# GRU step of a four-stage block: the reset gate's product alone and first, the update gate's sigmoid taken in rows before it is turned

**Trace summary.** One profiled execution on the slowest core, in us unless ns is written; L12 is line 12 of the kernel. 1 busy time (PEld: TensorE's weight loads), 2 busy tenths in 40 slices (PEclk: granted clock), 3 DMA queues, 4 the chain that ended last, 5 costly groups with the idle time before them and its releaser, 6 DMA issues.

```text
span 483.7 us, 18726 instructions; the slowest of 8 cores (473.2 to 483.7 us)
## 1 busy us (share of the span) xinstructions
PE 355.6 (74%) x8412; PEld 271.5 (56%) x8412; DVE 237.0 (49%) x991; ACT 150.8 (31%) x602; POOL 28.7 (6%) x42
## 2 busy tenths in 40 slices
PE   3055999777799999888887666666666666666664
PEld 2012434433679899787576555555555555555553
DVE  3464443654433334331455655555555555555554
ACT  1002235366323223412232332333323323323332
POOL 8200000000011001120000000000000000000000
PEclk9555557979999999998899999999999999999998
DMA  2423619996000000000000000000000000000000
GB/s 69 118 80 91 210 57 281 332 283 193 1 1 1 2 1 1 1 1 0 3 5 4 3 4 5 4 4 4 4 4 5 4 3 4 5 3 4 5 4 24
DMA packets 12294, 22.12 MB, mean 46 GB/s; under 512 B 2450, under 2 KB 9590, under 8 KB 11958
## 3 DMA queue, kind: packets, MB, share of 16 engines
q1 hardware_dynamic: 11904, 20.82, 14.0%
q10 hardware_dynamic: 310, 0.10, 0.1%
HBM read 19.43 MB, written 1.44 MB: 43 GB/s over the span
## 4 chain that ended last, share of the span: by engine, by line
DVE 19%; PE 19%; ACT 11%; issue 3%; DVEq 0%
PE ps L1739 18%; DVE work L1824 7%; ACT work L1788 5%; ACT work L1790 5%; DVE work L1833 5%; DVE work L1825 5%; DVE work L1827 2%; PE ps L1730 1%; PE ps L1779 0%; DVE gi L1809 0%; DVE work L1840 0%; PE ps L1736 0%; DVEq L1723 0%; DVE ps L1819 0%
## 5 line engine op out<-in xcount | busy, mean ns | idle before, releaser
L1739 PE MATMUL ps<-w_hh,work 128*2 128x128 f32 (+1 forms) x4096 | 108.0, 246 | 72.8 <-DVE work L1833 72.8
L1739 PEld LDWEIGHTS ps<-w_hh,work 128*2 128x2 f32 x4096 | 82.6, 85 | 98.1 <-DVE work L1833 96.5
L1739 PE MATMUL ps<-gi,ident 128*2 128x64 f32 (+1 forms) x3072 | 80.3, 237 | 0.8 <-DVE ps L1819 0.8
L1786 ACT ACTIVATE work<-work 128x4 f32<-128x4 f32 x128 | 26.5, 207 | 163.5 <-DVE work L1824 163.5
L1824 DVE STREAM_TRANSPOSE work<-ps 128x64 f32<-128x64 f32 x128 | 32.3, 252 | 68.2 <-PE ps L1739 68.0
L1739 PEld LDWEIGHTS ps<-gi,ident 128*2 128x2 f32 x3072 | 62.0, 85 | 2.4 <-DVE ps L1819 1.2
L1833 DVE TENSOR_TENSOR_SCAN work<-work 128x12 f32<-128x12 f32 x128 | 23.4, 183 | 35.2 <-ACT work L1790 35.2
L1822 DVE STREAM_TRANSPOSE work<-ps 128x64 f32<-128x64 f32 x128 | 35.9, 280 | 0.7 <-PE ps L1739 0.7
L1825 DVE STREAM_TRANSPOSE work<-ps 128x64 f32<-128x64 f32 x128 | 33.6, 262 | 0.0
L904 DVE TENSOR_REDUCE cols<-ps 128x2 f32<-128x512 f32 x32 | 21.2, 688 | 24.5 <-PE ps L401 24.0
L401 PE MATMUL ps<-ring 75*128 75x256 bf16 x64 | 18.5, 413 | 18.5 <-DMA ring<-k_scratch 17.2
(11 more groups left out here) (188 smaller groups left out, 417.1 us busy)
## 6 DMA issues: line engine op xcount, KB each, us to landing
big<-in_L_cond_qkv_w SPq DMA_DIRECT2D x1, 6144.0 KB, 24.4
ring<-in_L_cond_out_w SPq DMA_DIRECT2D x1, 2048.0 KB, 29.3
ring<-in_L_cond_ffn_w SPq DMA_DIRECT2D x2, 1024.0 KB, 23.0
cond_w<-in_L_cond_ada_w SPq DMA_DIRECT2D x1, 1536.0 KB, 6.9
ring<-q_scratch SPq DMA_DIRECT2D x4, 288.0 KB
ring<-k_scratch SPq DMA_DIRECT2D x4, 288.0 KB
k_scratch<-work SPq DMA_DIRECT2D x4, 192.0 KB, 6.3
w_qkv<-in_L_cond_W_qkv SPq DMA_DIRECT2D x1, 768.0 KB, 7.6
```

The source lines that it names most:

```text
L1739: return nc.tensor.matmul(m.ps[SLAB * j:SLAB * j + B, g + t % 2, 0:w.free_size()], state, w, tile_position=(0, SLAB * j), skip_group_check ...
L1786: nc.scalar.activation(rz.rearrange("p (c s) -> p c s", s=2)[:, :, 1], r_cols[:, 0:COLS], ACT.Sigmoid).then_inc(pair_s, 1)
```

**Starting point.**

- median of 3 runs (lowest, highest): 486.89 us (485.93, 487.45)
- span of the profiled execution, slowest core: 483.7 us (cores: 473.2 to 483.7)
- granted TensorE clock from 250 us to 475 us: 1.00
- busy, whole span: PE, DVE, ACT: 355.6, 237.0, 150.8 us
- one GRU step, from one first product to the next (402.15 to 404.05 us): 1.90 us
- L1825 DVE, hidden half turned: 262 ns each
- L1827 DVE, update gate turned: 208 ns each
- L1788 ACT, update sigmoid: 207 ns each
- L1790 ACT, tanh: 208 ns each
- chain from 400 to 405 us: PE L1739 39.7%, DVE L1824 15.2%, L1833 11.6%, L1825 11.0%, ACT L1788 8.3%, L1790 7.8%, issue 6.6%, DVE L1827 3.5%

**Reference program.**

```python
x = x + L0(x, cond)          # three attention stages, x is [16, 128, 256]
x = x + L1(x, cond)
x = x + L2(x, cond)
def cell(h, xt):             # L3: one step; 128 of them, one after the other
    gi = xt @ W_ih + b_ih
    gh = h @ W_hh + b_hh
    i_r, i_z, i_n = split(gi, 3);  h_r, h_z, h_n = split(gh, 3)
    r = sigmoid(i_r + h_r)
    z = sigmoid(i_z + h_z)
    n = tanh(i_n + r * h_n)
    return (1 - z) * n + z * h
x = x + scan(cell, h0=cond, x over time)
```

**Modification.** The state's products come in three groups of 64 columns: reset, hidden, update, each with its own semaphore; the hidden share gets a bank of its own, and the injected input of n moves into the upper half of the update gate's bank. ScalarE reads the update gate's bank in rows (128x64) and takes its sigmoid there, and VectorE turns the result between the first and the last scan, straight into the scan's operand.

```diff
--- before.py
+++ after.py
@@ -1693,29 +1693,30 @@
     gi = m.gi[:].rearrange("p h (j g f) -> p h j g f", j=QUADS, g=4)
     x3T = m.x3T[:].rearrange("p k (h n) -> p k h n", h=HALVES)
     states = w.take((N + 2) * STRIDE)
-    r_cols, z_cols = w.take(UNITS), w.take(UNITS)
+    r_cols, z_rows = w.take(UNITS), w.take(UNITS)
     halves = w.take(2 * UNITS)
     rz = w.take(2 * COLS)
-    z3 = w.take(3 * COLS)
+    z3 = w.take(3 * UNITS)
     npre = w.take(2 * COLS)
     res = w.take(B * D)
-    names = ("gru_bias gru_gi_ps gru_later_ps gru_gi gru_zeroed gru_first gru_injected gru_rn_ps gru_z_ps gru_ni_turned "
-             "gru_r_turned gru_z_turned gru_r_and_hidden gru_n_and_z gru_npre gru_state gru_back_ps gru_summed gru_stored").split()
-    (bias_s, gi_ps, later_ps, gi_s, zeroed, set_s, injected, rn_ps, z_ps, ni_turned,
-     r_turned, z_turned, pair_s, nz_s, npre_s, state_s, back_ps, summed, stored) = [sem(x) for x in names]
-
-    RH, Z, NI, GI, LATER = 0, 2, 4, 4, 6
+    names = ("gru_bias gru_gi_ps gru_later_ps gru_gi gru_zeroed gru_first gru_injected gru_r_ps gru_h_ps gru_z_ps gru_ni_turned "
+             "gru_r_turned gru_z_rows gru_z_turned gru_r_and_hidden gru_n gru_npre gru_state gru_back_ps gru_summed gru_stored").split()
+    (bias_s, gi_ps, later_ps, gi_s, zeroed, set_s, injected, r_ps, h_ps, z_ps, ni_turned,
+     r_turned, z_rows_s, z_turned, pair_s, n_s, npre_s, state_s, back_ps, summed, stored) = [sem(x) for x in names]
+
+    R, HID, Z, GI, LATER = 0, 2, 4, 4, 6
     GATES = ((0, 2 * D), (2 * D, 3 * D))
     PIECES = 3 * D // P
     piece = lambda i: m.ps[:, LATER + i // 4, i % 4 * P:(i % 4 + 1) * P]
     bank = lambda g, t: m.ps[:, g + t % 2, 0:UNITS]
-    hidden = lambda t: m.ps[:, RH + t % 2, UNITS:2 * UNITS]
+    added = lambda t: m.ps[:, Z + t % 2, UNITS:2 * UNITS]
 
     spread = lambda v: v.rearrange("p (c k) -> p k c", k=KT)
+    z_cols = z3.rearrange("p (c k s) -> p k c s", k=KT, s=3)[:, :, :, 2]
     half = lambda s: halves.rearrange("p (c k s) -> p k c s", k=KT, s=2)[:, :, :, s]
 
     w_quads = m.w_hh[:].rearrange("p k (g j f) -> p k j g f", g=3, j=QUADS)
-    w_rh, w_z = w_quads[:, :, :, 0:3:2], w_quads[:, :, :, 1]
+    w_r, w_z, w_h = w_quads[:, :, :, 0], w_quads[:, :, :, 1], w_quads[:, :, :, 2]
 
     triples = lambda t: states[:, STRIDE * (t + 1):STRIDE * (t + 1) + 3 * COLS]
     triple = lambda t: triples(t).rearrange("p (c s) -> p c s", s=3)
@@ -1745,17 +1746,19 @@
                 if at == 0:
                     pe.wait_ge(gi_s, 2 if h == 0 else 2 + PIECES)
                 if t >= 2:
-                    pe.wait_ge(z_turned, t - 1)
-                for g, f in ((RH, slice(0, 2)), (Z, 2), (NI, 3)):
+                    pe.wait_ge(z_rows_s, t - 1)
+                for g, f in ((R, 0), (HID, 1), (Z, slice(2, 4))):
                     for j in range(QUADS):
-                        mm = product(g, t, j, m.ident[:, at::STEPS], gi[:, h, j, f], start=True, stop=(g == NI))
+                        mm = product(g, t, j, m.ident[:, at::STEPS], gi[:, h, j, f], start=True, stop=False)
                 mm.then_inc(injected, 1)
 
             def gates(t):
                 if t > 0:
                     pe.wait_ge(state_s, t)
                 state = triple(t).rearrange("p (b k) s -> p k b s", k=KT)
-                for g, w_g, done in ((RH, w_rh, rn_ps), (Z, w_z, z_ps)):
+                for g, w_g, done in ((R, w_r, r_ps), (HID, w_h, h_ps), (Z, w_z, z_ps)):
+                    if g == Z:
+                        pe.wait_ge(ni_turned, t + 1)
                     for k in range(KT):
                         for j in range(QUADS):
                             mm = product(g, t, j, state[:, k, :, 1], w_g[:, k, j], start=False, stop=(k == KT - 1))
@@ -1776,7 +1779,7 @@
             every = states.rearrange("p (t s) -> p t s", s=STRIDE)
             for b in range(B):
                 for k in range(KT):
-                    mm = nc.tensor.transpose(m.ps[:, RH + b, k * P:(k + 1) * P], every[:, 2:N + 2, 3 * (KT * b + k) + 1], m.ident[:])
+                    mm = nc.tensor.transpose(m.ps[:, R + b, k * P:(k + 1) * P], every[:, 2:N + 2, 3 * (KT * b + k) + 1], m.ident[:])
                 mm.then_inc(back_ps, 1)
 
         @block.scalar
@@ -1784,11 +1787,13 @@
             for t in range(N):
                 act.wait_ge(r_turned, t + 1)
                 nc.scalar.activation(rz.rearrange("p (c s) -> p c s", s=2)[:, :, 1], r_cols[:, 0:COLS], ACT.Sigmoid).then_inc(pair_s, 1)
-                act.wait_ge(z_turned, t + 1)
-                nc.scalar.activation(z3.rearrange("p (c s) -> p c s", s=3)[:, :, 2], z_cols[:, 0:COLS], ACT.Sigmoid).then_inc(nz_s, 1)
+                act.wait_ge(z_ps, t + 1)
+                if t > 0:
+                    act.wait_ge(z_turned, t)
+                nc.scalar.activation(z_rows, bank(Z, t), ACT.Sigmoid).then_inc(z_rows_s, 1)
                 act.wait_ge(npre_s, t + 1)
                 nc.scalar.activation(triple(t)[:, :, 0:3:2], npre.rearrange("p (c s) -> p c s", s=2)[:, :, 1:2].broadcast_to([P, COLS, 2]),
-                                     ACT.Tanh).then_inc(nz_s, 1)
+                                     ACT.Tanh).then_inc(n_s, 1)
 
         @block.vector
         def _(dve):
@@ -1798,10 +1803,10 @@
             v.memset(states[:, 0:2 * STRIDE], 0.0).then_inc(bias_s, 1)
             dve.wait_ge(bias_s, 2)
             dve.wait_ge(m.gru_loaded, 16 * 7)
-            v.memset(z3.rearrange("p (c s) -> p c s", s=3)[:, :, 1], -1.0)
+            v.memset(z3[:, 0:3 * COLS].rearrange("p (c s) -> p c s", s=3)[:, :, 1], -1.0)
             v.tensor_copy(triple(0)[:, :, 1], m.h0[:].rearrange("p b k -> p (b k)")).then_inc(set_s, 1)
 
-            v.memset(m.ps[:, 0:NI, 0:2 * UNITS], 0.0)
+            v.memset(m.ps[:, 0:Z, 0:UNITS], 0.0)
 
             gated = lambda t: t.rearrange("p (g j f) -> p g j f", j=QUADS, f=UNITS)
             for c, ((lo, hi), slots) in enumerate(zip(GATES, (slice(0, 3, 2), slice(3, 4)))):
@@ -1816,21 +1821,23 @@
                 v.tensor_tensor(gi[:, 1, i % 2 * 2:i % 2 * 2 + 2, (0, 2, 3)[i // 2]], piece(i).rearrange("p (j f) -> p j f", f=UNITS),
                                 m.gi_bias[:, 0, i * P:(i + 1) * P].rearrange("p (j f) -> p j f", f=UNITS), ALU.add).then_inc(gi_s, 1)
 
-            v.memset(m.ps[:, NI:NI + 2, 0:UNITS], 0.0).then_inc(zeroed, 1)
+            v.memset(m.ps[:, Z:Z + 2, 0:2 * UNITS], 0.0).then_inc(zeroed, 1)
             for t in range(N):
                 dve.wait_ge(injected, t + 1)
-                v.transpose(half(1), bank(NI, t)).then_inc(ni_turned, 1)
-                dve.wait_ge(rn_ps, t + 1)
-                v.transpose(spread(r_cols), bank(RH, t)).then_inc(r_turned, 1)
-                v.transpose(half(0), hidden(t)).then_inc(pair_s, 1)
-                dve.wait_ge(z_ps, t + 1)
-                v.transpose(spread(z_cols), bank(Z, t)).then_inc(z_turned, 1)
+                v.transpose(half(1), added(t)).then_inc(ni_turned, 1)
+                dve.wait_ge(r_ps, t + 1)
+                v.transpose(spread(r_cols), bank(R, t)).then_inc(r_turned, 1)
+                dve.wait_ge(h_ps, t + 1)
+                v.transpose(half(0), bank(HID, t)).then_inc(pair_s, 1)
                 dve.wait_ge(pair_s, 2 * (t + 1))
 
                 v.tensor_tensor_scan(npre, rz, halves[:, 0:2 * COLS], 0.0, ALU.mult, ALU.add).then_inc(npre_s, 1)
-                dve.wait_ge(nz_s, 2 * (t + 1))
-
-                v.tensor_tensor_scan(states[:, STRIDE * (t + 2) - 1:STRIDE * (t + 2) - 1 + 3 * COLS], z3, triples(t), 0.0,
+                dve.wait_ge(z_rows_s, t + 1)
+                v.transpose(z_cols, z_rows).then_inc(z_turned, 1)
+                dve.wait_ge(z_turned, t + 1)
+                dve.wait_ge(n_s, t + 1)
+
+                v.tensor_tensor_scan(states[:, STRIDE * (t + 2) - 1:STRIDE * (t + 2) - 1 + 3 * COLS], z3[:, 0:3 * COLS], triples(t), 0.0,
                                      ALU.mult, ALU.add).then_inc(state_s, 1)
                 if 0 <= t - KT * PIECES < PIECES:
                     later_bias(t - KT * PIECES)
@@ -1838,7 +1845,7 @@
                 dve.wait_ge(back_ps, b + 1)
                 order = "p (j k u) -> p k j u"
                 v.tensor_tensor(res[:, b * D:(b + 1) * D].rearrange(order, j=QUADS, k=KT),
-                                m.ps[:, RH + b, 0:D].rearrange("p (k j u) -> p k j u", k=KT, j=QUADS),
+                                m.ps[:, R + b, 0:D].rearrange("p (k j u) -> p k j u", k=KT, j=QUADS),
                                 m.X[:, b].rearrange(order, j=QUADS, k=KT), ALU.add).then_inc(summed, 1)
 
         @block.sync
```

**Estimate beforehand.** The prediction took one chain of 128 dependent GRU steps, 1.90 us each, to bound the kernel from about 243 us on. Steps of 1.73 us save 22 us, 21 after hand-overs: 466 us, range 459 to 475.

**Outcome.** Slower: a run takes 5.5% more time than it did.

| | before | after |
|---|---|---|
| median of 5 runs, us (lowest) | 487.45 (485.93) | 512.50 (508.87) |
| ratio, 95% interval | | 1.055 (1.051 to 1.059) |
| span of the profiled execution, slowest core, us | 483.7 | 506.2 |
| granted TensorE clock, 250 to 475 us | 1.00 | 1.00 |
| matmul instructions of a GRU step (each with one weight load) | 56 | 72 |

The kernel became 5.5% slower. The step grew by 0.165 us, times 128 = 21 us, which is nearly all of the 22.5 us between the two spans. Before, the step was the same each time (1.90 us at the median and at the mean).

What follows compares the result with a forecast made beforehand.

Steps and rivals of the forecast that it cites:

- All of these lie on the path; the update gate only fills the gaps: GRU step: products 0.24 us after state scan, reset turning 0.68 later, sigmoid 0.29 later, first scan 0.24 later bound it.
- The reset gate can be turned 0.47 us after the first product in place of 0.68: Reset product without hidden columns: four bursts shrink by about 54 ns each, 0.21 us, so turning begins earlier.
- The update sigmoid of 128x64 from PSUM takes 0.23 us and fits ahead of tanh: Added ScalarE work: estimated from a 278 ns copy of 128x128, placed between 0.95 and 1.19 us, tanh from 1.20.
- First scan at 0.99 (before: 1.21): First scan: runs from 0.99 to 1.16 us, after reset sigmoid ends near 0.97 and hidden half is turned by 0.95.
- The turning between the scans costs 0.03 us on the path, and the last scan starts at 1.48: Update gate's turning, 1.21 to 1.46 us, ends 0.03 us after tanh would release the last scan, which started at 1.66.
- Step of 1.73 us, gain 21 us: Whole GRU step: 0.17 us shorter, times 128 is 22 us, less a little for hand-overs.
- The strongest way to the other side: Sigmoid and turning in rows take 0.2 us more each, delaying tanh: step 1.95 us, kernel 493 us; chance of slower 0.04.

**Why the prediction was wrong.**

The prediction said 466 us, by a step of 1.73 us in place of 1.90; the kernel took 512.5 us, with a mean step of 2.065 us. Times within a step are counted from its first product.

**Main cause: TensorE ran out of instructions.** Splitting the 128-column product of reset and hidden into two of 64 columns keeps the columns and adds 16 matmuls and 16 weight loads to each step, 144 instructions in place of 112. Instructions come by DMA in 16 KB packets, one for each block of 128 matmuls with their weight loads. The kernel before used one up in 4.34 us and never waited. The new order would use one up in 1.79 x 128 / 72 = 3.18 us, but they came every 3.67 us on average, so TensorE stopped with its operands ready, every 128 matmuls, at a different place of the step each time. The step became 2.065 us: 21 us more than before over 128 steps, and 35 us more than the same chain unhindered (1.795 us). The split alone, in the kernel before, took 512.4 us: all of the loss. With sixteen small matmul instructions that nobody waits for, put behind the injection of each step, the kernel before took 504.9 us; with eight, 487.5 us, no loss at all. The changed kernel with 16 matmul instructions of its injection left out took 471.6 us.

Point by point:

- *"All of these lie on the path; the update gate only fills the gaps"*: the prediction's path went from the first product over turning, sigmoid and scans to the next product. That is true of the semaphores, and the step of reasoning that failed was to stop there. The split was costed by its columns (54 ns a burst less for the reset product) and at nothing for its instructions, since TensorE had idle time in each step. A stream of instructions has a rate of its own, which idle time of the engine inside a step doesn't show. The count per step (56 to 72 matmuls) could be read from the diff; that a block of 256 needs some 3.6 us could not be read from the kernel before, since its blocks, at 4.34 us, never waited.
- *The reset gate can be turned 0.47 us after the first product in place of 0.68.* Right: 0.48 us in a step without a stop. Four bursts, 54 ns less each.
- *The update sigmoid of 128x64 from PSUM takes 0.23 us and fits ahead of tanh.* Right: 0.22 us, from 0.92 to 1.14, tanh at 1.25.
- *First scan at 0.99 (before: 1.21).* It started at 1.04. Turning the hidden half took 0.31 us, not 0.26, starting at 0.70, so this ended last and not the reset sigmoid.
- *The turning between the scans costs 0.03 us on the path, and the last scan starts at 1.48.* Under-sized: it started at 1.56. The turning took 0.29 us, not 0.25, and ended at 1.47, with tanh, which ended at 1.46. The term that was left out is the hand-over. The last scan now has two waits in front of it, first for the turning and then for tanh, and started 0.10 us after tanh's end in place of 0.03. That the second wait is the cause is read from the trace, where an instruction of VectorE's sequencer now stands there (0.02 us, with 0.04 us behind it), and wasn't tested. That the wait is for VectorE itself isn't it: the first scan waits for VectorE's own turning too, behind one wait, and started 0.03 us after it. With the sigmoid in rows and the turning between the scans alone, products as before, the kernel took 496.2 us, ratio 1.016: slower by these 0.07 us a step.
- *Step of 1.73 us, gain 21 us.* The chain without stops takes 1.795 us: with 56 matmul instructions a step the kernel took 471.6 us, a gain of 15.5 us, three quarters of the forecast. So the mechanism of the gain was right, and mis-sized by 0.06 us a step. It was there, and was more than eaten.
- *The strongest way to the other side* was seen in a row sigmoid and a turning longer by 0.2 us each, with a step of 1.95 us and 493 us. It was another one: the row sigmoid was as short as forecast, and the slow side came from TensorE's instruction supply. The sum was wrong too: by the prediction's own times sigmoid and turning follow each other there (0.95 to 1.38, 1.40 to 1.85), so that the step would be some 2.12 us and the kernel some 515 us. That this is close to the measured time is chance.

What stays open: the average block is not one number. It was 3.61 us with spare matmuls, 3.67 in the changed kernel and 3.69 with the split alone, though all have 72 matmul instructions a step. From one stop to the next TensorE took one of three times, near 3.45, 3.73 and 4.00 us. The shortest made up 55% of the pairs of stops with the spare matmuls, 34% in the changed kernel and 23% with the split alone; what picks among them, the traces don't show. Why the spare matmuls cost 18 us and the split 25 us at the same count is partly this. All runs used all eight cores, so whether a core alone would get its instructions sooner wasn't measured, nor was the split product with the update gate turned as before.

**What to carry to other kernels.**

In a long unrolled chain of small matmuls, count TensorE's instructions (matmuls and weight loads; each product of this code left two of each in the trace) per microsecond before and after a change, and compare with the packets of the instruction queue: here 59 a microsecond (112 in 1.90 us) ran freely, 67 (128 in 1.90 us) still did, and 144 in 1.79 us (80) did not, being held near 70. A wide product cut into two that start earlier is paid for in instructions; win them back elsewhere in the step, or keep it whole. Count the waits in front of an instruction on the path, too: here a second one went with 0.07 us a step. If a trace shows TensorE idle for "issue" at places that wander through a loop, divide the instruction count between two stops before looking for a wait.

**What the runs showed of the hardware that was not expected.**

- TensorE's instructions came in blocks of 256, in 16 KB packets. A block in 3.80 us gave no stop, and where the kernel would have used one up in 3.18 us it got it in 3.67 us on average. The transfer itself took 0.9 to 1.5 us of that, on all cores. It began 1.0 to 1.7 us after TensorE had gone on from a stop, and TensorE went on from the next stop 1.2 to 1.6 us after it had ended; the trace doesn't show what these times consist of. So the limit was the time from one block to the next, and more than two thirds of that were not the moving of bytes.
- The limit is a threshold: 8 more matmul instructions a step cost 0.0%, 16 cost 3.8%.
- ScalarE's sigmoid on 128x64 from PSUM took 223 ns in the changed kernel and 206 ns with the products as before, against 207 ns for 128x4 from SBUF: sixteen times the columns for 16 ns at most.
- VectorE's turning of 128x64 took 208 to 302 ns; where it reads, where it writes and what runs ahead of it differ between the lines, and no run separates them.
- VectorE's last scan started 0.03 us after tanh had ended when it had one wait in front of it, and 0.10 us after it when it had two.
